# Graph network with five edge passes, one Trainium2 core: query rows of the 8-head pass kept in the accumulator

## The chip, the cores and the metric

One core of one Trainium2 chip. The metric is the device time in microseconds (us) of one launch. Engines are named as the profile names them: PE is TensorE's matrix multiply and PEld its weight load, DVE is VectorE, ACT is ScalarE, POOL is GpSimd, SP is SyncE, which only issues transfers here. Each engine works its own queue in order and meets the others through semaphores. A row of a timeline gives start, length, engine, line and operation; `x12` is a run of twelve.

## The reference

There are 6250 nodes with 256 features and 106250 edges sorted by target (self loops included). Four layers follow one another, each with a residual and a layer norm. The change touches the second, attention with eight heads over the edges of each target:

```python
q = (feats @ Wq.T + bq).reshape(bs, NHEAD, HDIM)   # NHEAD 8, HDIM 32; k and v alike
sim = einsum('hed,hed->eh', q[:, c], k[:, r]) * scale   # c: target, r: source of each edge
p = exp(sim - segment_max(sim, c)[c])
out_e = (p / segment_sum(p, c)[c]) * v[:, r]
agg = segment_sum(out_e, c);  return agg @ Wo.T + bo
```

Layers 1 and 4 are sums over the edges with weights, layer 3 is two attention rounds (4 heads, then 1). That makes five edge passes, L = 0 to 4. Pass 1 is the 8-head pass.

## The kernel before

**Tiles and windows.** Edges lie in 880 tiles of 128, each tile belonging to one block of 128 targets (49 blocks, `blk_r` holds the block of each tile). For each tile PE multiplies a one-hot matrix (`ohc`, edges to targets) with the 128 gathered rows and DVE adds the result to the block's window of `acc` (`add_window`, line 1367). `acc` is 49 windows of `AW` = 264 float32 in SBUF; in pass 1 a window is 256 sums and 8 denominators. Results of PE go round four PSUM banks, `agp`.

**Pass 1, by batches of 16 tiles** (`softmax_batches`: 55 batches, a loop of two batches with the first and the last ones written out). The body for batch b works on the scores of b and the sums of batch c = b - 1. On DVE its order is written out by hand (`batch`, from line 1574): products of queries and keys for two tiles (`pair`, line 1429) and their reduction to scores (`dots`, line 1419), eight rounds; `begin_sums` (lines 1529 and 1530) rescales the open window; `weigh_four` (line 1509) multiplies four tiles of values with their weights; single `add`s lie between the rounds; then a drain and semaphore `s` (line 1612), `hot_turned` (line 1409: the turned one-hot of the next batch, 128x2048 bf16), and the softmax chain `ch1`, `ch2`, `ch3` with `add(12, 14)` and `add(14, 16)` between.

**PE in pass 1** (`batch` there, from line 1046): `dest_rows` (line 987) turns the block's query rows into one row per edge with `oht`, two tiles a call, three bf16 parts each: six matmuls into one PSUM bank of `qe`, a ring of two. Order: `dest_rows` 2 and 3, windows 0 to 3, `dest_rows` 4 and 5, windows 4 to 7, `dest_rows` 6 and 7, windows 8 to 11, `turn_scores` (line 1018, waits for `s`), windows 12 and 13, `rows_of` (1028 to 1030), windows 14 and 15, `cols_of` (1036, 1037), `dest_rows` 0 and 1 of the next batch, `turn_back` (1042, 1043).

**ACT** makes `ohc` for the sums (`hot_four`, lines 744 and 747), then waits for `ch3` and makes exp, weights and `corr` (765 to 773, semaphore `w`). `begin_sums` waits for that `w`. **SP** loads for each tile the 128 query rows of its block from `q_t` (line 530, 192 KB) into an eight-slot ring `qw`, two tiles after each `qe`. **POOL** gathers keys and values (`kv_t`, line 685, 256 KB a tile).

**Order rules in the code.** `add_window` waits for `added` of the add before it, so that two adds in a row don't overlap. PE's window k waits until add k - 4 is done. `products` round r waits for `qe` of round r; `dest_rows` r waits for the products of round r - 2.

**Passes 2 and 3** (32 tiles a batch, 28 batches each): DVE makes the turned one-hot (128x4096) after `ch3`; PE's `load_places` reads 32 block numbers into registers after `cols_of`, and `dest_scores` (line 974) uses them as addresses.

The node phase of pass 0 makes the tables: `q_t` holds the three bf16 parts of each query (768 wide).

Of the kernel before, what the change touches and what calls it, by code (L numbers as in the profile page):

```python
# [73 lines left out]
def past(L):  # L74

    return sum(NBS[1:L])
# [11 lines left out]

def staged(L):

    return (NB + 1) * L
# [55 lines left out]
def gnn_kernel(nc, a, out):  # L147
    ctx = ExitStack()
    with ctx:
# [17 lines left out]
        q_t = dram("q_t", (NP, 3 * D), BF16)  # L167
# [5 lines left out]
        link = dram("link", (T,))  # L173
        table = [a["x"], kv_t, g1_t, g2_t, xs_t]

        acc = sb("acc", [128, NT * AW])
# [38 lines left out]
        banks = [ctx.enter_context(nc.psum_tensor(f"bank{k}", [128, 512], F32)) for k in range(8)]  # L215
        agp, qe, m0, m1 = banks[0:4], banks[4:6], banks[6], banks[7]
# [8 lines left out]
        qw = aux[:, 0:3072].bitcast(BF16).rearrange("p (k w) -> p k w", k=8)  # L225
        prod = aux[:, 3072:4096].rearrange("p (r t w) -> p r t w", r=2, t=2)
# [66 lines left out]
        wmore = sb("wmore", [128, 7, 256])  # L293
        wraw0 = aux[:, 0:2048].rearrange("p (u v) -> p u v", u=8)
# [11 lines left out]
        pq = view(4, 384).bitcast(BF16)  # L306
# [22 lines left out]
        s_mkst = sem("masks_stored")  # L329
        shared_sems = {k: sem(k) for k in ("staged", "added", "wready")}  # L330
        PASS = []
        for L in range(5):
            p = {"agg": sem(f"agg{L}"), **shared_sems}
            if L == 1:
                p.update({k: sem(f"{k}{L}") for k in (
                    "wv", "oc", "oht", "rx", "s", "st", "ch1", "row", "ch2", "col", "ch3", "px", "pb", "w",
                    "mk0", "mk1")})
                p.update({k: sem(f"{k}{L}") for k in (
                    "qe", "prod", "red", "qw0", "qw1", "qw2", "qw3")})
# [74 lines left out]
        def _(sp):  # L414
# [27 lines left out]
            for L in range(5):  # L442
                p, H, G = PASS[L], HEADS[L], GS[L]
                R = G * H
                if L == 0:
# [8 lines left out]
                    sp.wait_ge(s_mkst, 80)  # L454
                q = NODE[L]
                if H:
# [4 lines left out]
                    rel_row(0)  # L461
                col = lambda v: v.rearrange("(k p) -> p k", p=128)
# [39 lines left out]
                if H:  # L502
                    def windows(i, o, scores, sums):
# [16 lines left out]
                        for k in range(G):  # L520
# [91 lines left out]
        def _(pool):  # L612
# [50 lines left out]
            for L in range(5):  # L663
# [29 lines left out]
                for n in range(NT):  # L693
# [6 lines left out]
                    if L == 0:  # L700
                        pool.wait_ge(q["r0"], n + 1)
                        pool.nop(nofuse=True)
                        g_.tensor_copy(pq[:, n % 4, 256:512], pr[:, n % 4, :]).then_inc(q["q1"], 1)
                        if n % CHUNK == CHUNK - 1 or n == NT - 1:
                            c = n // CHUNK
                            pool.wait_ge(q["bt"], n + 1)
                            pool.nop(nofuse=True)
                            g_.memset(acc[:, c * CHUNK * AW:(n + 1) * AW], 0.0)
# [7 lines left out]
        def _(act):  # L716
            barrier(act)
            for L in range(5):
                p, H, G = PASS[L], HEADS[L], GS[L]
                R = G * H  # L720
                q = NODE[L]
# [11 lines left out]
                if H:  # L733
# [15 lines left out]

                    def chain(i, o, scores, sums):  # L750
                        b, rset, _, par, _ = batch_at(L, i, o)
                        c, _, _, _, _ = batch_at(L, i, o - 1)
                        if sums and L < 3:
                            for g in range(tiles_of(L, c) // 4):
                                hot_four(c, g)
# [4 lines left out]
                        act.wait_ge(p["oht"], b + (past(L) + 1))  # L760
# [12 lines left out]
                        act.activation(corr[:, par, 0:H], m1[:, 272:272 + H], ACT.Identity, scale=first_in[:, par, 0:1],  # L773
# [42 lines left out]
                for s in range(NT + 12):  # L816
# [36 lines left out]
                    if n is not None and L < 3:  # L853
# [4 lines left out]
                        if L == 0:  # L858
                            act.activation(po[:, n % 4, :], ob[:, :], ACT.Copy).then_inc(q["po"], 1)
                            act.activation(pq[:, n % 4, 0:256], banks[6 + n % 2][:, 0:256], ACT.Copy)\  # L860
# [8 lines left out]
        def _(pe):  # L869
# [37 lines left out]
            for L in range(5):  # L907
# [4 lines left out]
                vo, width = VALS[L], SUMS[L]  # L912
# [14 lines left out]
                def window_sum(slot, hot, k):  # L927

                    return mm(agp[k % 4][:, 0:width], ohc[:, hot, :], rg[:, slot, vo:vo + width], start=True, stop=True)  # L929
# [13 lines left out]
                else:  # L943
# [6 lines left out]
                    def add_tiles(b, rset, k0, k1):  # L950

                        for k in range(k0, k1):
                            if k % 4 == 0:
                                if L < 3:
                                    pe.wait_ge(p["oc"], b * (G // 4) + (fours(L) + k // 4 + 1))
                                if L != 3:
                                    pe.wait_ge(p["wv"], b * (G // 4) + (fours(L) + k // 4 + 1))
                                else:
# [870 lines left out]
```

## Time and profile before

| | us |
|---|---|
| median of 3 runs | 7087.34 (7085.92 to 7090.16) |
| the profiled execution | 7089.84 |
| its span, first to last instruction | 7088.0 |
| PE, DVE, POOL busy (64% of the span each) | 4556.0, 4541.5, 4510.1 |
| ACT busy (25%) | 1771.3 |
| pass 1 (from about 1508 to about 3058) | 1550 |

Instructions of one engine overlap a little: the next starts before the last has left the pipe. So the mean length of a row is more than what one instruction takes from the engine, and the distance between two starts is the price in a full stretch. A releaser behind `<-` is what ended an engine's idle time; "issue" means that nothing in the profile did.

### The profile page before, as it was taken

To read this page: it belongs to the slowest core of one execution; us is meant where nothing else is said; L and a number is where in the kernel's file an instruction comes from. 1 tells how busy PE (TensorE), PEld (TensorE's weight loads), DVE (VectorE), ACT (ScalarE), POOL (GpSimd) and SP (SyncE) were. 2 spreads that over 40 slices of the span, in tenths; PEclk is the share of its full clock that TensorE was granted. 3 is DMA by queue.
4 is the path that set the end of the run, shared out by engine and by line. 5 is a ranking of instruction groups with operands and counts; after the bars stand their busy time and mean duration, and the time that the engine had idled before them with its cause. 6 is when DMAs were issued, how large, how long until landed. Compare 5 with 4: busy or idle time off the path is not lost.

```text
span 7088.0 us, 101780 instructions
## 1 busy us (share of the span) xinstructions
PE 4556.0 (64%) x17172; PEld 3057.5 (43%) x17173; DVE 4541.5 (64%) x12192; ACT 1771.3 (25%) x4933; POOL 4510.1 (64%) x4940
## 2 busy tenths in 40 slices
PE   3555555867777777785666766566666635555556
PEld 1433343444444444463444444344444423433343
DVE  5555554558998998874666666655656564544446
ACT  0000000523333333343333433433333340000004
POOL 5777776145555555516777776277777737777771
PEclk6777777977887888886777777777777767777776
DMA  3333334378888888845444445244444453333334
GB/s 81 105 105 105 105 105 100 108 240 291 291 293 288 291 292 291 284 135 148 129 129 129 128 129 108 78 135 129 129 134 129 126 132 105 105 105 105 105 104 89
DMA packets 499049, 1084.13 MB, mean 153 GB/s; under 512 B 105385, under 2 KB 296492, under 8 KB 491469
## 3 DMA queue, kind: packets, MB, share of 16 engines
q0 software_dynamic: 240064, 696.46, 35.4%
q1 hardware_dynamic: 258603, 384.24, 16.2%
q14 instruction: 345, 2.83, 0.1%
q8 instruction: 37, 0.61, 0.0%
HBM read 1010.63 MB, written 71.05 MB: 153 GB/s over the span
## 4 chain that ended last, share of the span: by engine, by line
PE 30%; POOL 22%; issue 20%; DVE 17%; DVEq 5%; DMA 3%; ACT 2%; POOLq 0%; ACTq 0%; SPq 0%
POOL ring L685 21%; PE bank L929 17%; DVE acc L1367 5%; PE bank L974 2%; DVE aux L1429 2%; DVE ring L1509 2%; PE bank L1156 2%; PE bank L987 2%; DMA ring<-g_t,stage 2%; DVE ohc L1373 1%; PE bank L1109 1%; DVE sc L1419 1%; DMA aux<-q_t 1%; DVEq L1367 1%; DVEq L1612 1%
## 5 line engine op out<-in xcount | busy, mean ns | idle before, releaser
L929 PE MATMUL bank<-ring,ohc 128*128 128x256 f32 (+3 forms) x8800 | 3080.4, 507 | 1372.5 <-DMA ring<-xs_t,stage 399.1
L929 PEld LDWEIGHTS bank<-ring,ohc 128*128 128x128 f32 x8800 | 2069.7, 250 | 2223.5 <-issue 1056.6
L1367 DVE TENSOR_TENSOR acc<-acc,bank 128x256 f32 (+3 forms) x4400 | 1857.0, 422 | 1475.3 <-PE bank L929 1325.8
L685 POOL DMA_INDIRECT ring<-g_t,stage x1760 | 1769.1, 1005 | 521.7 <-issue 480.6
L685 POOL DMA_INDIRECT ring<-kv_t,stage x880 | 863.6, 981 | 667.4 <-PE bank L929 422.0
L685 POOL DMA_INDIRECT ring<-in_x,stage x880 | 834.5, 948 | 273.8 <-issue 256.4
L685 POOL DMA_INDIRECT ring<-xs_t,stage x880 | 834.1, 948 | 260.8 <-issue 256.9
L744 ACT ACTIVATE ohc<-iota,rel_c 128x128 f32<-128x128 f32 x1760 | 558.1, 388 | 243.5 <-PE bank L929 243.2
L793 ACT ACTIVATE aux<-bank 128x512 f32<-128x512 f32 (+1 forms) x26 | 14.9, 572 | 2227.6 <-PE bank L1098 2227.6
L1509 DVE TENSOR_TENSOR ring<-ring 128x1024 f32<-128x1024 f32 (+1 forms) x550 | 554.9, 1009 | 9.4
L765 ACT ACTIVATE cl<-cl 128x1 f32<-128x1 f32 (+3 forms) x111 | 22.5, 203 | 2151.7 <-DVE mx L1502 2151.7
L987 PE MATMUL bank<-aux,oht 128*128 128x256 bf16 x2640 | 446.7, 327 | 152.4 <-DVE aux L1429 113.1
L987 PEld LDWEIGHTS bank<-aux,oht 128*128 128x128 bf16 x2640 | 286.3, 117 | 284.0 <-DVE aux L1429 172.1
L1373 DVE TENSOR_SCALAR ohc<-iota,rel_c,relx 128x128 f32<-128x128 f32 x883 | 321.9, 365 | 89.6 <-issue 88.0
L780 ACT ACTIVATE ring<-ring 128x256 f32<-128x256 f32 x880 | 353.9, 493 | 2.3
L1376 DVE TENSOR_SCALAR ohc<-iota,rel_c 128x128 f32<-128x128 f32 x883 | 270.8, 307 | 103.3 <-issue 103.3
L747 ACT ACTIVATE ohc<-ohc,onesm 128x512 f32<-128x512 f32 x440 | 317.6, 722 | 32.3
L1429 DVE TENSOR_TENSOR aux<-bank,ring 128x512 f32<-128x512 f32 x440 | 301.1, 684 | 36.8 <-PE bank L987 25.4
L1419 DVE TENSOR_REDUCE sc<-aux 128x16 f32<-128x512 f32 x440 | 300.4, 683 | 4.0
L1021 PE MATMUL bank<-ident,sc 128*128 128x128 f32 (+3 forms) x112 | 35.6, 417 | 370.4 <-DVE sc L1448 370.4
L1514 DVE TENSOR_SCALAR ohc<-iota,rel_c 128x128 f32<-128x128 f32 x880 | 214.6, 306 | 27.6 <-issue 27.2
L1156 PE MATMUL bank<-wproj,ring 128*128 128x512 f32 (+2 forms) x588 | 209.4, 480 | 26.6 <-ACT ring L850 16.3
(274 smaller groups left out, 3914.9 us busy)
## 6 DMA issues: line engine op xcount, KB each, us to landing
aux<-q_t SPq DMA_DIRECT2D x880, 192.0 KB, 5.0
aux<-relb_t SPq DMA_DIRECT2D x56, 1024.0 KB
relx<-relb_t SPq DMA_DIRECT2D x55, 512.0 KB
ring<-g_t,stage POOLq DMA_INDIRECT x1760, 2.8
x<-ring SPq DMA_DIRECT2D x21, 896.0 KB, 4.3
ring<-x SPq DMA_DIRECT2D x21, 896.0 KB, 9.4
mk<-mk SPq DMA_DIRECT2D x445, 32.1 KB
ring<-in_x,stage POOLq DMA_INDIRECT x880, 2.8
```

The costliest lines, as they stand in the source:

```text
L685: g_.indirect_dma_start(out=rings[L][:, slot, 0:W], out_offset=None, in_=table[L][:, :], in_offset=bass.IndirectOffsetOnAxis(ap=stage[:, s ...
L744: act.activation(ohc[:, at_k + j, :], iota[:, :], ACT.Abs, scale=-1.0, bias=rel_c[:, ds(c * G + 4 * g + j, 1)])
L747: act.activation(ohc[:, at_k:at_k + 4, :], ohc[:, at_k:at_k + 4, :], ACT.Relu, scale=-1.0, bias=onesm[:, 0:1]).then_inc(p["oc"], 1)
L780: ins = act.activation(row, row, ACT.Copy, scale=rg[:, rset * G + k, 256:257])
L929: return mm(agp[k % 4][:, 0:width], ohc[:, hot, :], rg[:, slot, vo:vo + width], start=True, stop=True)
L987: ins = mm(qe[r % 2][:, 256 * j:256 * j + 256], oht[:, par, 128 * k:128 * k + 128], qw[:, k % 8, 256 * part:256 * part + 256], start=part ...
L1156: ins = mm(ob[:, 0:w1], xv[:, 128 * k:128 * k + 128], wproj[:, k, 0:w1], start=k == 0, stop=k == 1 and L > 0)
L1367: tt(win, win, agp[k % 4][:, 0:width], ALU.add).then_inc(p["added"], 1)
L1373: ins = v.tensor_scalar(ohc[:, k % 8, :], iota[:, :], rel, ew_c[:, ds(b * G + k, 1)], ALU.is_equal, ALU.mult)
L1419: v.tensor_reduce(sc[:, par, 0:R].rearrange("p (h t) -> p t h", h=H)[:, 2 * r:2 * r + 2, :], prod[:, r % 2, :, :].rearrange("p t (h d) -> ...
L1429: tt(prod[:, r % 2, :, :], qe[r % 2][:, :].rearrange("p (t w) -> p t w", t=2), rg[:, rset * G + 2 * r:rset * G + 2 * r + 2, 0:256], ALU.mu ...
L1509: return tt(vv, vv, wv, ALU.mult)
```

## The change

1. **Where queries lie.** `acc` gets one window more. The first two bf16 parts of block n's queries are written by pass 0's node phase into window n + 1 (512 bf16 in the 256 floats of the sums); only the third goes to `q_t`, which is 256 wide. `dest_rows` takes parts one and two straight from `acc` at an address from a register, and part three from `qw`. PE therefore runs `load_places` (16 registers) in pass 1 too.
2. **Additions scale the old value.** A window holds queries when its first tile arrives, so each add in pass 1 becomes `win * same[tile] + agp`, with `same` 0 for the first tile of a block and 1 otherwise, a column picked by a register. `same` is made in the preparation, stored, and loaded broadcast (128 x 880) ahead of pass 1. POOL's clearing of `acc` before pass 1 shrinks to the eight denominator columns.
3. **Rounds of four tiles.** `dest_rows`, `pair` and `dots` work on four tiles: 12 matmuls, then 128x1024. `qe` takes four banks, so `agp` has three in pass 1 (window k waits for add k - 3) and `m0`, `m1` share one. `prod` has one buffer.
4. **DVE's order in pass 1.** Adds come in pairs; adds 10 and 11 come after `s`; the fourth `weigh_four` is gone: ACT weighs tiles 12 to 15 with 32 instructions of 128x32.
5. **`hot_turned` goes from DVE to ACT** in passes 1, 2 and 3, as two activations (Abs, then Relu of 1 - x), after `hot_four` 3 (2 in a short batch).
6. Small: blocks without edges are cleared after pass 1; SP's waits for `qe` come every four tiles.

```diff
-        q_t = dram("q_t", (NP, 3 * D), BF16)
+        q_t = dram("q_t", (NP, D), BF16)
-        acc = sb("acc", [128, NT * AW])
+        acc = sb("acc", [128, (NT + 1) * AW])
+        qe4 = [psum[:, 2048:3072], psum[:, 3072:4096]]
+        AGP = [4, 3, 4, 4, 4]
+        q_at = lambda n, part: accb[:, 2 * AW * (n + 1) + D * part:2 * AW * (n + 1) + D * part + D]
+                if L == 1:
+                    sp.dma_start(same, same_t[:].rearrange("(o e) -> o e", o=1).to_broadcast([128, T])).then_inc(s_same, 16)
...
-                                if k % 2 == 0:
-                                    wait(sp, p["qe"], b * 8 + (k // 2 - 1))
+                                if k % 4 == 0:
+                                    sp.wait_ge(p["qe"], b * 4 + (k // 4 + 1))
...
+                    def hot_turned(b, par):
+                        act.wait_ge(p["rx"], b * 16 + (16 * past(L) + 16))
+                        act.activation(turned[L][par], relb[L], ACT.Abs, scale=-1.0, bias=iota_p[:, 0:1])
+                        act.drain()
+                        act.activation(turned[L][par], turned[L][par], ACT.Relu, scale=-1.0, bias=onesm[:, 0:1])\
+                            .then_inc(p["oht"], 1)
...
+                        for g in range(min(hots, 3)):
+                            hot_four(c, g)
+                        if L == 1 and sums:
+                            for k in range(12, 16):
+                                for h in range(H):
+                                    part = rg[:, cset * G + k, 256 + 32 * h:288 + 32 * h]
+                                    ins = act.activation(part, part, ACT.Copy, scale=rg[:, cset * G + k, po_ + h:po_ + h + 1])
+                            ins.then_inc(p["wa"], 1)
+                        for g in range(3, min(hots, 4)):
+                            hot_four(c, g)
+                        if feed:
+                            hot_turned(b + 1, (o + 1) % 2)
+                        for g in range(4, hots):
+                            hot_four(c, g)
...
-                        for j in range(2):
-                            k = 2 * r + j
-                            for part in range(3):
-                                ins = mm(qe[r % 2][:, 256 * j:256 * j + 256], oht[:, par, 128 * k:128 * k + 128],
-                                         qw[:, k % 8, 256 * part:256 * part + 256], start=part == 0, stop=part == 2)
+                        for j in range(4):
+                            k = 4 * r + j
+                            to, hot = qe4[r % 2][:, 256 * j:256 * j + 256], oht[:, par, 128 * k:128 * k + 128]
+                            at_ = pe.snap(edos[k], min_val=0, max_val=NT - 1) * (2 * AW)
+                            mm(to, hot, accb[:, ds(at_ + 2 * AW, D)], start=True, stop=False)
+                            mm(to, hot, accb[:, ds(at_ + (2 * AW + D), D)], start=False, stop=False)
+                            ins = mm(to, hot, qw[:, k % 8, :], start=False, stop=True)
...
-                            for g in range(3):
-                                if scores:
-                                    dest_rows(b, par, 2 * g + 2)
-                                    dest_rows(b, par, 2 * g + 3)
-                                sums_of(4 * g, 4 * g + 4)
+                            if scores:
+                                dest_rows(b, par, 2)
+                            sums_of(0, 4)
+                            if scores:
+                                dest_rows(b, par, 3)
+                            sums_of(4, 12)
...
                             if feed:
+                                load_places(nb)
                                 dest_rows(nb, npar, 0)
                                 dest_rows(nb, npar, 1)
                             if scores:
                                 turn_back()
...
-                    tt(win, win, agp[k % 4][:, 0:width], ALU.add).then_inc(p["added"], 1)
+                    if L == 1:
+                        v.scalar_tensor_tensor(win, win, same[:, ds(b * G + k, 1)], agp[k % AGP[L]][:, 0:width],
+                                               ALU.mult, ALU.add).then_inc(p["added"], 1)
...
                             pair(0)
                             dots(0)
-                            pair(1)
-                            dots(1)
                             begin_sums(c, window_at(cp, 0), cp)
                             weigh_four(0)
                             load_offsets(b, par, 0)
                             weigh_four(1)
+                            pair(1)
+                            add(0, 2)
+                            dots(1)
+                            add(2, 4)
+                            weigh_four(2)
                             pair(2)
...
                                 dve.drain()
                                 dve.sem_inc(p["s"], 1)
-                            if feed:
-                                hot_turned(b + 1, (o + 1) % 2)
+                            add(10, 12)
                             ch1(b, par, ub)
```

## Rows read from the trace of the kernel before

**Rows 1.** Busy time of each engine by stretch (us), then granted clock, DMA share, GB/s.

```profile
1560.00:3000.00 1440.00, 1046.65 (x4835) 697.84 (x4833) 1295.62 (x2682) 464.85 (x1378) 822.73 (x879) 0.81 0.88 291
```

**Rows 2.** Timeline of DVE in one batch of pass 1: spacing of starts.

```profile
2304.11 0.41 DVE L1529 TENSOR_TENSOR acc<-acc,corr 128x256 f32 x1
...
2308.62 0.42 DVE L1367 TENSOR_TENSOR acc<-acc,bank 128x264 f32 x1
2308.95 0.68 DVE L1429 TENSOR_TENSOR aux<-bank,ring 128x512 f32<-128x512 f32 x1
2309.55 0.42 DVE L1367 TENSOR_TENSOR acc<-acc,bank 128x264 f32 x1
...
2310.82 1.22 DVE L1509 TENSOR_TENSOR ring<-ring 128x1024 f32<-128x1024 f32 x1
2311.96 0.68 DVE L1429 TENSOR_TENSOR aux<-bank,ring 128x512 f32<-128x512 f32 x1
...
2320.89 0.75 DVE L1409 TENSOR_SCALAR oht<-relx,iota_p 128x2048 bf16<-128x2048 bf16 x1 [0.23 <-issue]
```

**Rows 3.** Timeline of all engines, from the end of that batch into the next.

```profile
2320.85 0.44 PE L1018 MATMUL bank<-ident,sc 128*128 128x128 f32 x1 [3.67 <-DVEq L1612]
...
2324.96 0.27 DVE L1476 TENSOR_TENSOR rows<-bank,cneg_r 1x120 f32<-1x120 f32 x1 [0.98 <-PE bank L1030]
...
2326.99 1.00 DVE L1367 TENSOR_TENSOR acc<-acc,bank 128x264 f32 x2
...
2327.05 0.55 PE L1036 MATMUL bank<-ones,rows 1*128 1x1 f32 x2 [0.18 <-DVE rows L1487]
...
2327.96 2.74 PE L987 MATMUL bank<-aux,oht 128*128 128x256 bf16 x12
...
2329.86 0.69 DVE L1429 TENSOR_TENSOR aux<-bank,ring 128x512 f32<-128x512 f32 x1 [0.41 <-PE bank L987]
...
2330.49 0.42 PE L1042 MATMUL bank<-ident,fw 128*128 128x128 f32 x1
...
2331.35 0.35 ACT L773 ACTIVATE corr<-bank,first_in 128x8 f32<-128x8 f32 x1
...
2332.51 0.41 DVE L1529 TENSOR_TENSOR acc<-acc,corr 128x256 f32 x1
```

**Rows 4.** Chain of waits at the batch before: start, us, what the chain runs through.

```profile
2299.94 2.69 PE bank L987 x12
...
2302.79 0.69 DVE aux L1429
```

**Rows 5.** Busy time and granted clock by stretch, end of a batch and its middle.

```profile
2320.00:2332.00 12.00, 10.97 (x39) 6.87 (x40) 8.97 (x24) 1.52 (x6) 7.75 (x9) 0.50 0.86 300
2332.00:2349.00 17.00, 10.18 (x57) 7.27 (x54) 16.89 (x31) 7.64 (x22) 9.43 (x11) 0.97 0.91 294
```

**Rows 6.** Groups by line and shape, DVE, whole span: count | busy, mean ns.

```profile
L1752 DVE SCALAR_TENSOR_TENSOR ring<-acc,rden,ring 128x256 f32<-128x256 f32 x49 | 25.0, 511 | 6.7 <-POOL ring L699 3.1
...
L1765 DVE TENSOR_TENSOR ring<-ring,vrow 128x256 f32<-128x256 f32 x49 | 20.5, 419 | 0.1
```

**Rows 7.** Timeline of PE in pass 2: what stands behind its `load_places`.

```profile
3613.58 0.35 PE L1036 MATMUL bank<-ones,rows 1*128 1x1 f32 x2 [1.01 <-DVE rows L1487]
...
3616.19 1.07 PE L929 MATMUL bank<-ring,ohc 128*128 128x261 f32 x2 [2.04 <-DVE acc L1367]
```

**Rows 8.** Timeline of PE where the clock was high at a batch's end.

```profile
2243.69 1.48 PE L987 MATMUL bank<-aux,oht 128*128 128x256 bf16 x12
```

**Rows 9.** Timeline of pass 1's first batch: a query load and PE's waits for one.

```profile
1508.11 4.79 SPq L530 DMA_DIRECT2D aux<-q_t  x8
...
1526.12 1.44 PE L987 MATMUL bank<-aux,oht 128*128 128x256 bf16 x6 [5.72 <-DMA aux<-q_t]
```

**Rows 10.** Groups by line and shape, ACT, whole span: count | busy, mean ns | idle before.

```profile
L780 ACT ACTIVATE ring<-ring 128x256 f32<-128x256 f32 x880 | 353.9, 493 | 2.3
L747 ACT ACTIVATE ohc<-ohc,onesm 128x512 f32<-128x512 f32 x440 | 317.6, 722 | 32.3
```

More of the change, by code:

```diff
@@ L86, in fours, with weighed @@
     return sum(TS[1:L]) // 4
+def weighed(L):
+    return (0, 0, 3 * NB, 3 * NB + TS[2] // 4)[L]
 def staged(L):
@@ L305, in gnn_kernel @@
         po = view(4, 512)
-        pq = view(4, 384).bitcast(BF16)
+        pq = view(4, 128, dt=BF16)
         at[0] = shared
@@ L335, in gnn_kernel @@
                 p.update({k: sem(f"{k}{L}") for k in (
-                    "wv", "oc", "oht", "rx", "s", "st", "ch1", "row", "ch2", "col", "ch3", "px", "pb", "w",
+                    "wv", "wa", "oc", "oht", "rx", "s", "st", "ch1", "row", "ch2", "col", "ch3", "px", "pb", "w",
                     "mk0", "mk1")})
@@ L748, in hot_four @@
                                        bias=onesm[:, 0:1]).then_inc(p["oc"], 1)
+                    def hot_turned(b, par):
[4 more added lines that the diff above has]
+                            .then_inc(p["oht"], 1)
+                    hot_turned(0, 0)
                     def chain(i, o, scores, sums):
                         b, rset, _, par, _ = batch_at(L, i, o)
[L752 to L755, printed above, removed]
+                        c, cset, _, _, _ = batch_at(L, i, o - 1)
+                        feed = scores and (not isinstance(b, int) or b + 1 < NBS[L])
+                        hots = tiles_of(L, c) // 4 if sums and L < 3 else 0
+                        for g in range(min(hots, 3)):
[12 more added lines that the diff above has]
+                            hot_four(c, g)
                         if not scores:
@@ L772, in chain @@
                                        m0[:, 128:128 + R].rearrange("p (h t) -> p t h", h=H), ACT.Copy)
-                        act.activation(corr[:, par, 0:H], m1[:, 272:272 + H], ACT.Identity, scale=first_in[:, par, 0:1],
+                        act.activation(corr[:, par, 0:H], m1[:, ONES[L]:ONES[L] + H], ACT.Identity, scale=first_in[:, par, 0:1],
                                        bias=first_in[:, par, 1:2]).then_inc(p["w"], 1)
@@ L927, in window_sum @@
                 def window_sum(slot, hot, k):
-                    return mm(agp[k % 4][:, 0:width], ohc[:, hot, :], rg[:, slot, vo:vo + width], start=True, stop=True)
+                    return mm(agp[k % AB][:, 0:width], ohc[:, hot, :], rg[:, slot, vo:vo + width], start=True, stop=True)
                 if not H:
@@ L993, in _ @@
                     else:
-                        gate(pe, p["es"], L - 1)
-                        load_places(0)
                         dest_scores(0, 0)
@@ L1531, in begin_sums @@
                         dve.drain()
-                    hot_turned(0, 0)
                     def batch(i, o, scores, sums):
@@ L1537, in batch @@
                         c, cset, _, cp, _ = batch_at(L, i, o - 1)
-                        feed = scores and (not isinstance(b, int) or b + 1 < NBS[L])
                         def add(k0, k1):
@@ L1663, in _ @@
                 if L == 2:
[L1664 removed]
+                    v.tensor_scalar(dcol[:, :], acc3[:, 0:NT, 260], 1.0, None, ALU.add)
                 if L == 3:
```

152 lines of the change are left out of this document (78 added, 74 removed).

## Prediction

> **What bounds the kernel now.** I read the view by stretches first. In pass 1 DVE is busy 1296 of 1440 us [rows 1], against 823 for POOL and 465 for ACT; DMA is at 0.88, but nothing in the steady part of the pass waits for a landing. Then I read one batch as a timeline. DVE starts one instruction behind the other: an add 0.33 us before the product that follows it, a product of 128x512 0.60 before the next, a weighing of 128x1024 1.14 [rows 2]. These distances, not the row lengths, are my prices. A batch takes 28.1 us and splits in three:
> - begin_sums to the semaphore `s`: 2304.11 to about 2320.7, 16.6 us, bound by DVE alone [rows 2].
> - `s` to the first dest_rows of the next batch: 2320.7 to 2327.96, 7.2 us. Here PE leads: it was idle 3.67 us until `s`, then DVE waits 0.98 us for rows_of [rows 3].
> - that dest_rows to begin_sums: 4.55 us here [rows 3], about 4.3 in the mean of neighbours. PE and DVE run neck and neck: the first product waits 0.41 us for PE [rows 3], and at the batch before the chain goes through twelve matmuls, 2.69 us, to the second product [rows 4].
>
> In this last part the granted clock is 0.50, so PE runs at 1.2 GHz; in the middle of the batch it is 0.97, 2.4 GHz [rows 5]. Twelve matmuls cost 2.74 us at the low level and 1.48 at the high one [rows 3, 8]. So the pass is DVE's, with PE one step behind it at the batch's edge, where it is slow.
>
> **Part one, begin_sums to s.**
> - Rounds: six products and six reductions of 128x512 at 0.60 (7.2 us) become six of 128x1024. That many elements take 1.14 in a weighing, so 6.84: -0.36 us.
> - The fourth weighing goes to ACT: -1.14.
> - Adds. Before, twelve lie ahead of `s`, each between two other instructions: 12 x 0.34 = 4.1 us. After, ten lie there, in five pairs. The second of a pair waits for the first: two in a row take 1.00 us from first start to last end [rows 3], so the second starts 0.58 after the first, not 0.34. Each add also reads a column scalar. A scalar_tensor_tensor of 128x256 with one took 511 ns, the plain addition 419 [rows 6]: +0.09 of length. It counts fully where the next instruction waits for this one; elsewhere between 0 and 0.09. I take 0.08 and 0.04: 1.04 a pair, 5.2 us, +1.1.
>
> The Trainium skill, "VectorE: DVE Perf Modes", section "The DRAIN you can't avoid", says that the next operation doesn't start until the pipe is empty, so that chaining costs nothing extra; by that a pair would cost no more than two single adds, and the batch would be 1.2 us shorter. The rows speak against it: an instruction of 0.42 us is followed after 0.33 [rows 2].
>
> Sum of part one: -0.4 us a batch, with ends of -1.1 (the scalar is free) and 0.0.
>
> **Part two, s to dest_rows.** DVE loses hot_turned (0.67 us from its start to the scan's) and gains adds 10 and 11 (1.04): +0.4, inside its wait of 0.98 for PE [rows 3]. If that cover were gone it would cost 0.4. PE gains load_places. In pass 2 the next matmul starts 2.61 us after cols_of begins [rows 7], for 32 registers, with cols_of running under it. Half as many should take 1.3 to 1.4 us; now the distance from cols_of to dest_rows is 0.91 [rows 3]. So +0.45 us; the ends are 0.2 (all but the reads hidden) and 1.7 (fixed, as in pass 2). Behind the load stand the rest of PE's queue and with it DVE's next product.
>
> **Part three, dest_rows to begin_sums.** The step that decides. Counting from the first matmul:
> - Before, the first product needs six matmuls. After it needs twelve, 2.74 us and 0.15 to hand over [rows 3, 4]: start at 2.9. Its predecessor ch3 has let go of DVE at 1.5, so DVE idles 1.4 us.
> - Product and reduction of 1024: 1.25 + 1.14, done at 5.3.
> - turn_back stands behind 24 matmuls, no longer behind 12. The second twelve took between 1.6 and 2.7 us in the before, as the clock recovers; with 2.1 turn_back starts at 4.85. From turn_back to the end of ACT's last step is 1.2 us [rows 3]: `w` at 6.05, begin_sums at 6.1.
>
> Against 4.3: +1.8 us, with ends of +1.3 and +2.6 (the second twelve at 2.74 and a handover more). Register addresses for 32 of 48 matmuls I set at nothing: a tile's three matmuls last 0.68 us at the low clock, while the register work is some tenth of that; at the high clock it could show by 0.1 us a round.
>
> **Hidden by other work.** ACT in pass 1: 16 hot rows 7.9 us as now, 32 small weighings at about 0.2 (extrapolated from 493 ns for 256 and 722 for 512 [rows 10], between 0.2 and 0.3), so 6.9 to 9.6; hot_turned 2 x 2.1 = 4.2; the chain 2. That is 21 to 24 of 30 us, and tiles 12 to 15 are weighed some 13 us after begin_sums, ahead of window 12 at about 17. In passes 2 and 3 hot_turned costs ACT about 8 us, in a stretch in which it waits for PE or for ch3; DVE's 1.28 us there lie beside PE's sums, so neither gain nor loss (ends -15 and +10 us in all). Node phase 0 is PE's: smaller stores and less clearing change nothing.
>
> **Query traffic.** It falls from 192 to 64 KB a tile. In the loop nobody waits for it. In the first batch PE waits 5.72 us and more for loads [rows 9]; there about 13 us go, and about 5 at the pass's end. Making, storing and loading `same` adds about 5 us.
>
> **Sum.** -0.4 + 0.45 + 1.8 = +1.85 us a batch; 54 batches give +100; with -18 and +5 it is +87. The profiled execution took 7089.8, 2.5 over the median: 7175 us on the median's scale. A measurement of this kernel tells 0.2%, 14 us, from no change. The forecast's own range is 7120 to 7235.
>
> **Rivals.**
> 1. *The clock stays high at the batch's edge.* PE's wait before turn_scores shrinks from 3.67 to about 1.4 us, since window 11 comes late, after add 8. Then part three is 4.15 us (twelve matmuls 1.48), part two is bound by DVE's chain and shorter by 0.5, and the batch gets 1.0 us shorter: -54, with the rest -67, 7020 us. For it: the drop to 0.50 follows that very wait. Against it: in the 7 us before `s` PE would be busy only a third of the time, windows 7 to 11 each waiting for an add, while now it is dense there. The skill's page "TensorE: Matmul & The Clock Gate", section "Why this matters for your kernels", asks for no long idle gaps between bursts to keep the clock; by that rule this rival would win, and the trace agrees only in that the low stretch follows the long wait. Chance 0.15.
> 2. *The clock is low for most of the batch* (the point is whether the thinner middle still holds 2.4 GHz). Windows at 1.0 us in place of 0.49 and dest_rows at 2.74 delay adds by some 0.7 us, and the second twelve in part three cost 0.65 more: +3.2 a batch, 7250 us. Chance 0.17.
> 3. *The terms cancel:* scalars free, load hidden, PE's edge partly high: 7087. Chance 0.08.
> 4. *The traffic was the hidden brake* and everything that gathers gains, 0.5 us a batch and the node phase too: 7050. Against it: DVE is 90% busy and waits for no landing. Chance 0.05.
>
> That the change doesn't do what it says is not open: the instructions follow from the text of the diff.
>
> **How the numbers follow.** Forecast 0.55. Slower by over 0.2%: 0.55 + 0.17 = 0.72. Same: 0.08. Faster: 0.15 + 0.05 = 0.20. Range 7060 to 7270: it takes in the forecast and rival 2, rival 3, and leaves out rival 1 and rival 4, 0.20 in all.
>
> **What would show it.** Right: in pass 1 the period from one begin_sums to the next is near 30 us; the first product of a batch waits more than 1 us for PE, and begin_sums waits for ACT's `corr`; the second add of a pair starts 0.6 us or more after the first; the granted clock at the edge is near 0.5; DMA share falls to about 0.65 and the time doesn't follow. Wrong: a period under 28 us; no wait in front of the first product; twelve matmuls at the edge in 1.5 us (rival 1) or windows of 1 us in the middle (rival 2); ACT late with tiles 12 to 15 or with the turned one-hot.

## Result, and the profile after

The changed kernel takes 7190.7 us (median of 4 runs, 7185.3 to 7196.6), 1.0147 times the kernel before measured beside it (7086.6 us; 95% interval of the ratio [1.0129, 1.0164]): 104 us slower. Its profiled execution took 7190.0 us with a span of 7188.2. The forecast was 7175 us, in 7060 to 7270.

The first gather of each pass marks the stages. These are the rows of the gathers' line, before and then after (duration min/median/max in ns, then first and last start).

```profile
L685 POOL DMA_INDIRECT ring<-g_t,stage x1760: 942/946/1991, 3213.4 to 5683.7; - x196
L685 POOL DMA_INDIRECT ring<-in_x,stage x880: 942/946/1042, 86.2 to 1204.4; - x176
L685 POOL DMA_INDIRECT ring<-kv_t,stage x880: 940/946/2027, 1492.7 to 3035.2; - x176
```

```profile
L707 POOL DMA_INDIRECT ring<-g_t,stage x1760: 942/946/1976, 3351.8 to 5785.4; - x196
L707 POOL DMA_INDIRECT ring<-in_x,stage x880: 942/946/1505, 88.6 to 1196.4; - x176
L707 POOL DMA_INDIRECT ring<-kv_t,stage x880: 940/946/1992, 1484.2 to 3165.9; - x176
```

| stretch, first to last gather | before | after | difference |
|---|---|---|---|
| pass 0 (`in_x`) | 1118.2 | 1107.8 | -10.4 |
| pass 1 (`kv_t`) | 1542.5 | 1681.7 | +139.2 |
| from there to pass 2 | 178.2 | 185.9 | +7.7 |
| passes 2 and 3 (`g_t`) | 2470.3 | 2433.6 | -36.7 |

The rest adds about +0.4. So pass 1 lost more than the whole difference, and two stretches that the forecast had at nothing gave 47 us back.

The batch of pass 1, answering to [rows 1] and [rows 5] (columns as there):

```profile
1560.00:3000.00 1440.00, 1036.13 (x4409) 633.33 (x4410) 1138.29 (x1967) 929.91 (x2867) 767.13 (x797) 0.79 0.66 196
```

```profile
2316.00:2336.00 20.00, 15.15 (x57) 9.00 (x57) 14.29 (x29) 9.30 (x24) 12.61 (x14) 0.66 0.81 251
2336.00:2346.80 10.80, 7.16 (x40) 4.62 (x39) 10.01 (x15) 10.58 (x40) 3.87 (x3) 1.00 0.39 98
```

DVE is busy 1138 of 1440 us where it was 1296, DMA's share went from 0.88 to 0.66, and neither made the pass shorter. A mean clock of 0.66 over the first 20 us (0.5 is the low level) means low for about two thirds of them, 13.6 us of the batch; in the last 10.8 us it is high.

DVE's line in part one, answering to [rows 2]: two adds 0.67 us apart, the next instruction 0.41 behind the second.

```profile
2309.28 0.48 DVE L1426 SCALAR_TENSOR_TENSOR acc<-acc,aux,bank 128x264 f32 x1
2309.95 0.49 DVE L1426 SCALAR_TENSOR_TENSOR acc<-acc,aux,bank 128x264 f32 x1 [0.20 <-DVE acc L1426]
2310.36 1.21 DVE L1475 TENSOR_REDUCE sc<-aux 128x32 f32<-128x1024 f32 x1
```

The edge, answering to [rows 3]. Read it by who stands waiting: PE 1.15 us in front of its first dest_rows (behind the register load), DVE 2.02 in front of the product, DVE again 1.19 for `corr`; every matmul between starts 0.21 us after the last one.

```profile
2327.65 0.35 PE L1089 MATMUL bank<-ones,rows 1*128 1x1 f32 x2 [1.15 <-DVE rows L1542]
...
2329.36 0.39 PE L1038 MATMUL bank<-acc,oht 128*128 x1 [1.15 <-issue]
...
2332.14 1.23 DVE L1484 TENSOR_TENSOR aux<-bank,ring 128x1024 f32<-128x1024 f32 x1 [2.02 <-PE bank L1040]
...
2334.46 0.42 PE L1095 MATMUL bank<-ident,fw 128*128 128x128 f32 x1
...
2335.82 0.42 DVE L1584 TENSOR_TENSOR acc<-acc,corr 128x256 f32 x1 [1.19 <-ACT corr L817]
```

The view of waits over 1440 us of pass 1 (47 batches; us in total, times, longest) says that this batch is the rule:

```profile
PE bank L974 <- DVE acc L1426: 195.5, 185, 2.0
...
DVE aux L1484 <- PE bank L1040: 96.0, 47, 2.1
...
DVE acc L1426 <- DVE acc L1426: 64.5, 354, 0.2
DVE acc L1584 <- ACT corr L817: 55.6, 47, 1.2
...
PE bank L1071 <- DVEq L1648: 38.9, 47, 1.2
PE bank L1038 <- DMA aux<-q_t: 38.4, 47, 2.0
```

For all kernels below I took the same distances from the timelines of pass 1 and averaged them over 53 batches (us): B is begin_sums, S the start of turn_scores, D the first dest_rows matmul of the next batch, P the first product after it, T turn_back. "load" is cols_of to D, a part of S to D.

| kernel | B to S | S to D | load | D to P | D to T | D to B | batch |
|---|---|---|---|---|---|---|---|
| before | 16.87 | 6.76 | 0.80 | 1.79 | 2.57 | 4.44 | 28.07 |
| after | 16.68 | 7.68 | 1.73 | 2.78 | 5.09 | 6.44 | 30.80 |
| e1_turn | 17.45 | 7.77 | 1.73 | 2.66 | 2.42 | 5.06 | 30.28 |
| e2_load | 17.44 | 6.91 | 0.83 | 2.69 | 4.46 | 5.68 | 30.03 |
| e5_single | 16.90 | 7.62 | 1.73 | 2.60 | 4.39 | 5.59 | 30.10 |
| e6_plain | 16.43 | 7.48 | 1.73 | 2.46 | 4.36 | 5.59 | 29.50 |
| f1_edge | 16.78 | 6.91 | 0.79 | 2.64 | 2.64 | 5.03 | 28.72 |
| f2_single | 16.14 | 6.35 | 0.57 | 2.51 | 2.84 | 4.90 | 27.40 |
| g_warm | 17.28 | 7.25 | 1.72 | 2.41 | 4.25 | 5.47 | 30.00 |
| b2_traffic | 16.79 | 6.74 | 0.78 | 1.80 | 2.58 | 4.44 | 27.97 |
| b3_act | 15.81 | 6.02 | 0.70 | 6.19 | 2.80 | 8.84 | 30.67 |
| b4_act | 15.83 | 6.01 | 0.72 | 1.86 | 2.63 | 4.50 | 26.34 |
| b5_warm | 15.82 | 5.07 | 0.51 | 2.00 | 2.75 | 4.65 | 25.54 |

### The profile page after: what moved, and what is told of

It is laid out like the page before. It is cut to its first block, busy times and chain, and to the rows that moved or that the text cites. A ratio compares the mean times of both kernels' runs of the same rounds, so it can differ in the third digit from the quotient of the medians.

```text
span 7188.2 us, 103666 instructions
## 1 busy us (share of the span) xinstructions
PE 4639.1 (65%) x17172; PEld 3045.8 (42%) x17173; DVE 4426.1 (62%) x11590; ACT 2761.4 (38%) x6915; POOL 4483.7 (62%) x4928
## 4 chain that ended last, share of the span: by engine, by line
PE 33%; POOL 19%; issue 19%; DVE 15%; DVEq 6%; DMA 4%; ACT 2%; ACTq 1%; POOLq 0%; SPq 0%
POOL ring L707 19%; PE bank L974 18%; DVE acc L1429 4%; PE bank L1023 3%; DVE acc L1426 2%; DMA ring<-g_t,stage 2%; PE bank L1211 2%; DVE ring L1564 1%; PE bank L1038 1%; PE bank L1039 1%; PE bank L1040 1%; DVE aux L1484 1%; PE bank L1164 1%; DVE ohc L1435 1%; DVEq L1648 1%
## 5 line engine op out<-in xcount | busy, mean ns | idle before, releaser
L974 PE MATMUL bank<-ring,ohc 128*128 128x256 f32 (+3 forms) x8800 | 3159.5, 511 | 1561.5 <-DMA ring<-xs_t,stage 422.8
L1429 DVE TENSOR_TENSOR acc<-acc,bank 128x256 f32 (+2 forms) x3520 | 1486.1, 422 | 1476.6 <-PE bank L974 1361.2
L1426 DVE SCALAR_TENSOR_TENSOR acc<-acc,aux,bank 128x264 f32 x880 | 428.3, 487 | 123.4 <-DVE acc L1426 76.1
L1564 DVE TENSOR_TENSOR ring<-ring 128x1024 f32<-128x1024 f32 (+1 forms) x495 | 487.2, 985 | 12.7 <-issue 5.4
L1038 PE MATMUL bank<-acc,oht 128*128 x880 | 305.9, 348 | 130.0 <-DMA aux<-q_t 69.9
L793 ACT ACTIVATE ring<-ring 128x32 f32<-128x32 f32 x1760 | 378.0, 306 | 0.0
L1484 DVE TENSOR_TENSOR aux<-bank,ring 128x1024 f32<-128x1024 f32 x220 | 268.4, 1220 | 122.1 <-PE bank L1040 122.0
L1438 DVE TENSOR_SCALAR ohc<-iota,rel_c 128x128 f32<-128x128 f32 x883 | 274.3, 311 | 97.7 <-issue 95.8
L1039 PE MATMUL bank<-acc,oht 128*128 x880 | 307.7, 350 | 0.0
L1040 PE MATMUL bank<-aux,oht 128*128 128x256 bf16 x880 | 306.9, 349 | 0.0
L1475 DVE TENSOR_REDUCE sc<-aux 128x32 f32<-128x1024 f32 x220 | 267.6, 1216 | 2.0
```

The source lines that it names most:

```text
L793: ins = act.activation(part, part, ACT.Copy, scale=rg[:, cset * G + k, po_ + h:po_ + h + 1])
L974: return mm(agp[k % AB][:, 0:width], ohc[:, hot, :], rg[:, slot, vo:vo + width], start=True, stop=True)
L1038: mm(to, hot, accb[:, ds(at_ + 2 * AW, D)], start=True, stop=False)
L1039: mm(to, hot, accb[:, ds(at_ + (2 * AW + D), D)], start=False, stop=False)
L1040: ins = mm(to, hot, qw[:, k % 8, :], start=False, stop=True)
L1426: v.scalar_tensor_tensor(win, win, same[:, ds(b * G + k, 1)], agp[k % AGP[L]][:, 0:width], ALU.mult, ALU.add).then_inc(p["added"], 1)
```

## Experiments

All ratios are to the kernel before, measured beside it, with their 95% intervals. "Under the changed kernel" is the difference of two such ratios, in us of a kernel of 7087.

### One step of the edge at a time

```diff
 dest_rows(nb, npar, 0)
+turn_back()
 dest_rows(nb, npar, 1)
-turn_back()
```

> The changed kernel with one step moved: turn_back stands between dest_rows 0 and dest_rows 1 of the next batch, no longer behind both. Theory (the edge of the batch costs the time): turn_back starts about 2.7 us after the first dest_rows matmul instead of 5.10, w comes 2.4 us earlier, and DVE's product and reduction (1.13 + 1.13 after the start at 2.78) end last: begin_sums at 5.2 us instead of 6.46, so 1.25 us a batch less, 54 batches: 67 us, about 7123 us. Rival (the time is in DVE's own instructions and in the pairs of adds, the wait for corr only fills a gap that the next round would have had anyway): under 20 us, 7170 to 7190.

Ratio 1.0129 [1.0112, 1.0146], some 13 us under the changed kernel where 67 were expected. The step did at its place what the theory said: D to T fell to 2.42 and D to B to 5.06 us, 1.38 less. But B to S grew by 0.77. The view of waits shows what moved in (the changed kernel has 38.4 and 0.6 us in these two lines):

```profile
PE bank L1038 <- DMA aux<-q_t: 98.3, 50, 3.0
...
DVE acc L1427 <- PE bank L974: 36.8, 50, 1.9
```

Its four executions lie far apart (7164.7 to 7194.9 us), and the profiled one is the fastest, 16 us under the median: so the table's batch is 0.52 us shorter, 28 us in all, where the ratio gives 13.

```diff
 sums_of(14, 16)
+load_places(nb)
 cols_of()
-load_places(nb)
 dest_rows(nb, npar, 0)
```

> The changed kernel with the load of 16 block numbers moved ahead of cols_of, where PE waits for ch2 anyway. Theory (the load is on the path at its place): cols_of to dest_rows falls from 1.71 us to about 0.9, 0.8 us a batch less, 43 us: about 7148 us. Rival (the load holds PE's queue long enough that cols_of and with it ch3 come late): cols_of starts up to 0.8 us later, nothing gained, 7185 to 7200.

Ratio 1.0085 [1.0068, 1.0102], 44 us under the changed kernel, as expected: the load came off the path whole (1.73 to 0.83 us) and cols_of didn't come later. Yet the sum is a coincidence. D to B fell by 0.76 too, and B to S rose by 0.76. So a shorter edge ran, both times, into a new wait of PE for query rows, in front of the first windows. The granted clock of the pass fell too, from 0.79 to 0.76 and 0.72, which is the rival of the next run.

```diff
-dest_rows(b, par, 2)
-sums_of(0, 4)
+sums_of(0, 3)
+dest_rows(b, par, 2)
+sums_of(3, 4)
 dest_rows(b, par, 3)
```

with both edge steps:

> The changed kernel with both edge steps (16 block numbers loaded ahead of cols_of; turn_back between dest_rows 0 and 1) and a third: windows 0 to 2 ahead of dest_rows 2 in PE's order, window 3 behind it. Theory (moving either edge step alone was partly given back since PE then stood at dest_rows 2 waiting for a query load, with the first windows queued behind it, so that add 0 came 0.7 us late): with the windows ahead of that wait nothing is given back; a batch is 16.8 + 6.9 + 5.1 = 28.8 us instead of 30.8, 54 batches: 108 us less, about 7090 us. Rival (what was given back came from a lower granted clock in the middle of the batch, which a shorter edge brings with it): the part from begin_sums to turn_scores stays at 17.5 us, 7125 us.

Ratio 0.9998 [0.9989, 1.0008], 106 us under the changed kernel. B to S is back at 16.78, D to B stays at 5.03, PE's wait for query rows is all but gone (0.05 us between B and S, my average, where the changed kernel has 0.58 and e1_turn 2.14), and the batch of 28.72 is the 28.8 of the expectation. The granted clock is back at 0.78 as well; but e5_single and e6_plain, below, have DVE's wait for windows at 0.81 and 0.79, with PE's wait for query rows and no fall of the clock. The three steps of PE's order are worth what the change had lost in all.

### The adds

```diff
 weigh_four(1)
+add(0, 1)
 pair(1)
-add(0, 2)
+add(1, 2)
 dots(1)
-add(2, 4)
+add(2, 3)
 weigh_four(2)
+add(3, 4)
 pair(2)
...
```

> The changed kernel with its adds ahead of s spread: single adds between the products, reductions and weighings, two pairs left instead of five. Theory (the second add of a pair waits for the first, 0.67 us from start to start instead of about 0.4 for an add that follows something else): three pairs less, each 0.25 to 0.3, 0.8 us a batch, 43 us: about 7148 us. Rival (pairing costs nothing, since the wait behind an add is paid wherever it stands, or PE with its three banks doesn't deliver the windows any earlier): 7180 to 7195; or slower, if PE's windows come too late for the earlier adds, by up to 0.5 us a batch, 7220.

Ratio 1.0091 [1.0074, 1.0108], 40 us under, as expected in size and not in place. B to S did not fall; it rose by 0.22, because windows and query rows came late (waits of PE and DVE that grew from 38.4 and 0.6):

```profile
PE bank L1038 <- DMA aux<-q_t: 91.5, 50, 2.8
...
DVE acc L1426 <- PE bank L974: 48.1, 38, 2.6
```

What fell was D to B, since the second twelve matmuls of the edge no longer all ran at the low clock (D to T 4.39). So this run alone doesn't show what a pair costs. The same order of adds on top of f1_edge, where the windows come in time, does:

> As f1_edge, and the adds ahead of s spread (two pairs left of five). Theory (each pair costs 0.25 to 0.3 us more than two separated adds, seen only where the windows come in time): 0.8 us a batch below f1_edge, 43 us: about 7050 us. Rival (a pair costs nothing over two single adds, and what spreading them gained alone came from the edge's clock): within 10 us of f1_edge.

Ratio 0.9888 [0.9871, 0.9904], 78 us under f1_edge. B to S fell by 0.64 us, near the 0.8 expected; S to D fell by 0.56 and D to B by 0.13 more, with the granted clock of the pass at 0.83 (f1_edge: 0.78). So the total is nearly twice the 43 us of the theory: half of it is in the part that has the pairs, and the rest lies behind `s`, where the rival's reason, the clock at the edge, may have its share.

```diff
-v.scalar_tensor_tensor(win, win, same[:, ds(b * G + k, 1)], agp..., ALU.mult, ALU.add)
+tt(win, win, agp..., ALU.add)
```

> The changed kernel with plain additions in pass 1: the old value isn't scaled by the column, so a window keeps the query bits that lay in it and the output isn't the reference's. Work and order are otherwise the same. Theory (the column scalar lengthens an add by 0.065 us, 0.487 against 0.422, which counts for both adds of a pair where the second waits for the first, and not elsewhere): 0.5 to 0.6 us a batch ahead of s, 27 to 33 us: about 7165 us. Rival (the scalar is free in the stream): 7190 to 7200.

Ratio 1.0053 [1.0037, 1.0070], 67 us under, twice the expectation. A pair of plain adds takes 0.56 us from start to start and 0.35 to the next instruction, where one with scalars takes 0.67 and 0.41. That is 0.16 a pair, 0.8 us for the five ahead of `s`. B to S fell by 0.25 only, since DVE waits about 0.5 us more there for windows, behind PE's wait for query rows (26.9 and 99.2 us in the view of waits, 0.6 and 38.4 in the changed kernel). One such wait, and a pair without:

```profile
2305.14 0.42 DVE L1426 TENSOR_TENSOR acc<-acc,bank 128x264 f32 x1
2306.10 0.43 DVE L1426 TENSOR_TENSOR acc<-acc,bank 128x264 f32 x1 [0.53 <-PE bank L974]
...
2310.75 0.99 DVE L1426 TENSOR_TENSOR acc<-acc,bank 128x264 f32 x2
2311.66 1.22 DVE L1472 TENSOR_REDUCE sc<-aux 128x32 f32<-128x1024 f32 x1
```

S to D fell by 0.20, which no run puts down to a cause. The other 0.85 us are the edge again, where the matmuls ran partly at the high clock. So a small gain on DVE ahead of the edge came with a higher level on PE at the edge; g_warm and b5_warm, below, ask what sets that level.

### Passes 2 and 3

```diff
 # L = 2 and 3 only
-act: hot_turned(b + 1, (o + 1) % 2)
+dve, behind ch3: v.tensor_scalar(turned[L][par], relb[L], iota_p[:, 0:1], None, ALU.is_equal)
```

> The changed kernel with the turned one-hot of passes 2 and 3 made by DVE again, as before; pass 1 keeps it on ACT. Theory (passes 2 and 3 are about 37 us shorter than before since DVE lost 1.28 us a batch in a stretch that it does bound): those two passes get 37 us longer again, 7227 us. Rival (the 37 us come from something else in the change, as the place of the PSUM banks or of the tables): no change, 7185 to 7195.

Ratio 1.0194 [1.0177, 1.0211], 33 us over the changed kernel. Its gathers of passes 2 and 3 take 2473.7 us, where the changed kernel's take 2433.6 and those of before 2470.3:

```profile
L707 POOL DMA_INDIRECT ring<-g_t,stage x1760: 942/949/1885, 3354.9 to 5828.6; - x196
```

The theory holds: the gain in these passes is the one-hot's move to ACT.

### Parts of the change on the kernel before

```diff
-sp.dma_start(qw[:, k % 8, :], q_t[ds(blk, 128), :])
+sp.dma_start(qw[:, k % 8, 0:256], q_t[ds(blk, 128), 0:256])
...
-qw[:, k % 8, 256 * part:256 * part + 256]
+qw[:, k % 8, 0:256]
```

> The kernel before with 64 KB of query rows loaded per tile instead of 192 KB: the first of the three parts only, which PE then multiplies three times, so the second and third parts of the queries are left out of the computation (the first counts three times). Matmuls, DVE's work and the order are as before. Theory (the traffic brakes nothing but the first batch): 7 to 15 us less, 7075 to 7083 us, a batch stays at 28.1 us. Rival (traffic was the hidden brake for the gathers): 0.5 us a batch and more, 7050 us or below.

Ratio 0.9980 [0.9971, 0.9990], 14 us. DMA's share fell from 0.88 to 0.73 and the batch stayed at 28.0. The hidden brake isn't there; this is all that the lighter queries could bring.

> The kernel before with the two ACT parts of the change alone: the turned one-hot made by ACT in passes 1 to 3, tiles 12 to 15 weighed by ACT in pass 1. Queries, rounds, adds and PSUM banks stay as before. Theory (these two parts gain, the rest of the change loses): the weighing takes 1.14 us a batch from DVE in a part that only DVE bounds, 54 batches: 62 us; the turned one-hot gives nothing in pass 1 (it lay in DVE's wait for rows_of) and 37 us in passes 2 and 3: 7090 - 99 = about 6990 us. Rival (ACT's extra work comes late for window 12 or for the next dest_rows, or slows the gathers' landing): 7060 to 7100. The forecast on record had passes 2 and 3 unchanged, by it 7030 us.

(Edits: `hot_turned` and the weighing of tiles 12 to 15 as in the change's items 4 and 5, `weigh_four(3)` removed.) Ratio 1.0150 [1.0133, 1.0167]: the theory (6990) is off by 200 us and the forecast (7030) by 160. The time is over the rival's 7060 to 7100 too, and its reasons are not what the trace shows. Passes 2 and 3 gained their 36 us (2434.6). B to S fell by 1.06, as expected. But one product in two batches waits 7 to 11 us with no releaser, at the first batch of the loop's two, and the queue of instruction loads moved more (second line; the kernel before had 345 packets, the changed one 335):

```profile
DVE aux L1461 <- issue: 211.8, 23, 10.8
```

```profile
q14 instruction: 460, 3.77, 0.1%
```

```profile
2276.08 0.29 DVE L1534 TENSOR_TENSOR mx<-bank,mx 128x128 f32<-128x128 f32 x1
2285.10 0.69 DVE L1461 TENSOR_TENSOR aux<-bank,ring 128x512 f32<-128x512 f32 x1 [8.73 <-issue]
```

```diff
+for _ in range(5):
+    dve.drain()
 dve.sem_inc(p["prod"], 2)
```

> b3_act with nothing changed but five empty drains of DVE ahead of pass 1, so that DVE's code for the loop lies four instructions further (in b3_act it lay two instructions ahead of its place in the kernel before, in this one two behind). Theory (b3_act lost its gain because DVE stood 8 to 11 us at the start of every second batch, in 23 batches of 47, each time while the queue of instruction loads moved packets, 460 of them in all against 345 before: the loop's code no longer stayed on the engine): the waits go, the instruction queue is back at about 340 packets, a batch takes about 26.3 us, and the time is 7090 - 54 * 1.8 - 37 = about 6955 us. Rival (the wait is for data, as gathered keys that land late because ACT's work or the query loads are in their way): the waits stay, 7180 to 7200 us.

Ratio 0.9829 [0.9813, 0.9845], 6981 us. The packets are 335, the batch is 26.34 us, D to P 1.86. Five empty drains ahead of the loop were worth about 225 us. The wait was for code: the rival, late data, would not have gone with them. The Trainium skill, "Runtime: NRT & Kernel Launch", section "Instruction fetch mechanics", says that a taken branch to code outside the part that an engine holds forces a load before it goes on; by that rule the loop's length and its place both count, and these two runs agree: 23 waits, 211.8 us in 47 batches, became 15.2 us in 54 with the shift. That the same DVE code fits at one place and not at another is shown; where the limit lies is not.

### The clock at the edge

```diff
-sums_of(4, 12)
+for k in range(4, 12):
+    sums_of(k, k + 1)
+    busy(6)      # matmuls of 128x104 bf16 that nobody reads
+busy(12)
 turn_scores()
```

> The changed kernel with idle work for PE in pass 1: six matmuls of 128x104 bf16 behind each of windows 4 to 11 and twelve more ahead of turn_scores, into free columns of a PSUM bank; nobody reads them. Theory (the low clock at the edge follows the thin work of PE in the 12 us before it, and costs the most where 24 matmuls stand in a row): the granted clock stays high through the edge, the first product starts 1.6 us after the first dest_rows instead of 2.78, begin_sums 4.2 to 5.0 us after it instead of 6.44: 1.4 to 2.2 us a batch less, 7070 to 7115 us. Rival (the clock isn't set by this idle time, or the added matmuls hold up windows): the edge stays at 0.21 us a matmul, 7190 us or more.

Ratio 1.0085 [1.0068, 1.0102], 44 us under the changed kernel, about half of what was expected. The granted clock of the pass went from 0.79 to 0.90:

```profile
1560.00:3000.00 1440.00, 1061.43 (x7406) 763.96 (x7404) 1169.90 (x2026) 951.06 (x2931) 783.42 (x820) 0.90 0.68 202
```

D to B fell by 0.97 us, S to D by 0.43, and B to S rose by 0.60. That rise comes with the two waits of e1_turn, PE for query rows (101.0 us) and DVE for windows (34.0); whether the added matmuls hold up windows as well, no run separates. The level does follow PE's work ahead of the edge: averaged over the 53 batches the granted clock from S to D is 0.97, where the changed kernel has 0.71. But in 49 of them it was low for a part of the edge: 0.69 from D to B, where the changed kernel has 0.55. Just ahead of D, PE still stands idle twice, 1.1 us for DVE's rows and 1.15 us behind the register load.

```diff
 # on b4_act
+for _ in range(12):
+    mm(m1[:, 280:504], oht[:, par, 0:128], oht[:, par, 0:224], start=True, stop=True)
 turn_scores()
```

> b4_act with twelve idle matmuls of 128x224 bf16 ahead of turn_scores, where PE waits about 2.5 us for DVE's scores anyway; they go to free columns of a PSUM bank and nobody reads them. Theory (the granted clock falls at the batch's edge since PE has just stood still there): turn_scores, rows_of, windows 12 to 15 and the edge's first matmuls run at the high level, DVE's waits there (0.58 us for turn_scores, 0.73 for rows_of, 0.54 for window 12) shrink by half or more: 0.6 to 1.2 us a batch less, 30 to 65 us, about 6930 us on the scale where b4_act took 6981. Rival (twelve matmuls of about 1.3 us don't change the level, or delay turn_scores): 6975 to 7010 us.

Ratio 0.9764 [0.9747, 0.9780], 6918.6 us, the fastest here and, by the ratios, 46 us under b4_act. The granted clock of the pass is 0.95 where b4_act had 0.85 (from D to B 0.94 and 0.68); the idle matmuls end before DVE's scores are there, then windows 12 and 13 take 1.15 us, and rows_of follows at once. The last line is DVE's wait for rows_of (b4_act: 39.5 us in 54).

```profile
2324.27 1.31 PE L1086 MATMUL bank<-oht 128*128 128x224 bf16 x12
2326.97 0.30 PE L1050 MATMUL bank<-ident,sc 128*128 128x128 f32 x1 [1.38 <-DVEq L1649]
2327.27 1.15 PE L958 MATMUL bank<-ring,ohc 128*128 128x264 f32 x4
2328.37 0.38 PE L1060 MATMUL bank<-ident,mx 128*1 128x128 f32 x2
```

and, from the view of waits,

```profile
DVE rows L1513 <- PE bank L1062: 13.3, 53, 0.3
```

S to D fell by 0.94 us, and D to B rose by 0.15: there DVE is the bound, so the clock has nothing more to give.

## Why the prediction was right, and where it wasn't

The median lies 16 us from the forecast and in its own range, and the reason for the loss is the one given. But the sum was right by errors on both sides.

- **Part one, -0.4 forecast, -0.19 measured.** The pair was priced at 1.04 us and takes 1.07 or 1.08: the scalar costs 0.16 a pair (e6_plain), not 0.12. The rest is rounding of the rounds and the weighing. Within its ends.
- **Part two, +0.45 forecast, +0.92 measured: the term that was mis-sized most.** Adds 10 and 11 were hidden as said. The step that failed is "half as many should take 1.3 to 1.4 us": the distance from cols_of to dest_rows became 1.73, not 1.35. Without a load it is 0.80; 16 registers add 0.93, or 0.058 each, and 0.80 and 32 times that make the 2.6 of pass 2 [rows 7]. I had halved the 2.61 with the 0.80 in it, which doesn't shrink. e2_load shows that it was all on the path, and all avoidable.
- **Part three, +1.8 forecast, +2.0 measured.** Product, turn_back and `corr` stood in the order and at the distances given (start at 2.78 for 2.9, DVE idle for 2.02 for 1.4). turn_back started at 5.09 instead of 4.85, since all 24 matmuls ran at the low clock and not half of them with a recovery. e1_turn and f1_edge confirm the step by taking it away. The register addresses, put at nothing, did cost nothing.
- **ACT, hidden as forecast.** The 32 small weighings take 6.87 us, 0.215 from start to start (the line through 493 and 722 ns leads to 0.29 at 32 columns, not to the 0.2 of the prediction). Tiles 12 to 15 are weighed 12.5 us after begin_sums, and ACT then waits 6.19 us for `ch3`.
- **Query traffic, -13 and -5 forecast.** From the first gather of pass 1 to the first begin_sums it took 56.2 us before and 52.8 after: -3.4; the stretch from the last gather to pass 2 grew by 7.7. On the kernel before alone the lighter load gave 14 us, and there (b2_traffic) the same two stretches are 45.7 and 172.8 us: -10.5 and -5.4, near the forecast. So the lighter load does what I expected, and what failed is that the rest of the change would leave these stretches alone. Batches that are 2.73 us longer reach into both; what else takes the gain back, no run separates. `same`, put at +5, can't be seen as more than 2.4: the first gather of pass 0 starts that much later, and from its last gather to the first of pass 1 it is 288.3 us before and 287.8 after.
- **Passes 2 and 3, "neither gain nor loss" (ends -15 and +10): wrong, -37.** "DVE's 1.28 us there lie beside PE's sums" failed: 0.66 of the 1.28 us came back in each of 56 batches, and e3_dve23 shows that they are the one-hot's. By the order in the code they count since adds that free PE's banks stand behind it in DVE's queue; no run tells that part.
- **Pass 0, not in the sum: -10.** It showed in every kernel built on the changed one (1107.3 to 1112.4 us) and in none built on the kernel before (1118.2 to 1125.9), pass 0's gathers taken from first to last. It isn't in the tiles. POOL stands still once, after the 32nd gather, for PE's first windows: from that gather to the next it is 14.3 us before and 2.9 after. PE starts at 122.69 and 114.20 us, when the first weights have landed, and SP issues their loads at 109.95 and 101.06, behind its wait for the stores of the preparation. The change adds a store there (`same_t`), and yet that wait ends earlier; why, stays open.

Counted together: 54 batches at +2.73 are +147 instead of +100, the passes 2 and 3 and pass 0 are -47 instead of 0.

**The rivals.** Rival 1 (clock high at the edge) did not come, and its ground was half right. The wait ahead of turn_scores did shrink, from 3.67 to 0.83 us (38.9 over 47), and the edge was low all the same, as the prediction held against it: ahead of it PE waits for add after add (195.5 us in all). With idle matmuls between those waits (g_warm), or in the one long wait of b5_warm, the level rose. Rival 2 came in part: by the granted clocks of 0.81 and 0.79 the low stretch grew from 10.7 to 12.9 us a batch, and it took in all 24 matmuls of the edge. Rival 4 fell with b2_traffic. What none of them held is that PE's queue order decides: with the first windows ahead of dest_rows 2, the register load early and turn_back between the two dest_rows, the same change is level with the kernel before, and with spread adds it is 1.1% faster.

**What the parts are worth.** ACT's share of the change, on the kernel before, gives 1.7% once its code lies well (b4_act). Queries in the accumulator with all steps mended (f2_single, which has ACT's share too) stay 0.6% behind that. So by these runs what comes with the move of the queries costs more than the 14 us of traffic that it saves. f2_single differs from b4_act by twelve matmuls ahead of the first product where six were (D to P 2.51 and 1.86 us), a scalar in each add, pairs of adds, the register load and three banks for the windows; no run sets these apart on that kernel.

## What to carry to other kernels

Where two engines run neck and neck at the edge of a loop's batch, look at what stands behind what in each queue before counting busy time: merging rounds makes the first result wait for the whole of the first group, and a step that the other engine needs (here turn_back) must not stand behind work for later. A gain at one place shows only after the next wait is out of the way, so judge single steps in the trace by their own distance and not by the total. And when an edit that should only take work away makes a loop slower by microseconds without a releaser, compare the packets of the instruction queue and shift the code.

## What the runs showed of the hardware

- DVE stood still for 7 to 11 us in every second batch of b3_act for code, in a loop two batches long; a shift by a few empty instructions removed it. The profile has this idle time as "issue".
- PE's load of registers from SBUF costs 0.058 us a register: 16 took 0.93 us on the path (0.80 to 1.73). A register in a matmul's address cost nothing at either clock: with it the matmuls start 0.21 us apart at the low level and 0.11 at the high one, as they do without.
- An add of 128x264 with a column scalar takes 0.487 us instead of 0.422; a pair of such adds takes 0.67 from start to start and 0.41 to an instruction that doesn't wait for it, a pair of plain ones 0.56 and 0.35.
- Twelve idle matmuls of 1.31 us in a wait of 2.7 us lifted the granted clock of the pass from 0.85 to 0.95 and the kernel by 0.65% (0.9829 to 0.9764).
